# Causal attention on one core: value products moved between the two score pairs of a step, and six banks for the first row maxima

### What does this kernel compute?

```python
def _L1_attn_ref(x, Wq, Wk, Wv, Wo):     # 16 heads of 16, b = 4, s = 1024
    q, k, v = ...                         # x @ W.T, by head
    scores = jnp.einsum('bhqd,bhkd->bhqk', q, k) / jnp.sqrt(jnp.float32(HD))
    rel = (jnp.arange(s)[None, :] - jnp.arange(s)[:, None]).astype(jnp.float32)
    scores = scores - (m * rel)[None]     # m: a slope for each head
    scores = jnp.where(causal_mask[None, None], scores, -jnp.inf)
    attn = jax.nn.softmax(scores, axis=-1)
    out = jnp.einsum('bhqk,bhkd->bhqd', attn, v)
    out = out.transpose(0, 2, 1, 3).reshape(b, s, d)
    return out @ Wo.T
```

### What does the change do?

In each step the value products of the step before go between pair 0 and pair 1. For quads 1 and 2 those of the last step go into step 0 of the next unit. While a call of `attend` has no scores, the maxima use six banks instead of three, and the first scores wait until all maxima of the first two units are reduced.

```diff
+        def max_ring(unit):
+            return BANKS if unit is not None else 2 * BANKS
+        def ends_late(quad):
+            return quad in (1, 2)
...
                         pe.wait_ge(s_top_in[quad], 64 * (b + 1))
+                        if isinstance(u, int) and u == 0:
+                            pe.wait_ge(s_reduced, REDUCES * LAG)
...
                     def maxima(n, p):
                         first = HEADS * n + SLOTS * p
-                        if not (isinstance(mu, int) and mu == 0 and first + SLOTS <= BANKS):
-                            tile = first + SLOTS - BANKS
+                        ring = max_ring(unit)
+                        if not (isinstance(mu, int) and mu == 0 and first + SLOTS <= ring):
+                            tile = first + SLOTS - ring
...
-                        outs = [banks[:, MAX_BANK + (first + slot) % BANKS, :] for slot in range(SLOTS)]
+                        outs = [banks[:, MAX_BANK + (first + slot) % ring, :] for slot in range(SLOTS)]
...
-                    def mix(n):
+                    def mix(n, quad=unit and unit[1]):
+                        u = 4 * unit[0] + quad
...
                                 maxima(n, p)
-                        if unit is not None and n:
-                            mix(n - 1)
-                    if unit is not None:
+                            if p == 0 and unit is not None:
+                                if n:
+                                    mix(n - 1)
+                                elif ends_late(quad - 1):
+                                    mix(STEPS - 1, quad - 1)
+                    if unit is not None and not ends_late(quad):
                         mix(STEPS - 1)
...
-                                    dve.tensor_reduce(out, banks[:, MAX_BANK + (HEADS * n + h) % BANKS,
+                                    dve.tensor_reduce(out, banks[:, MAX_BANK + (HEADS * n + h) % max_ring(unit),
```

### What did one profiled run look like?

How to read it: one execution, slowest core, us unless ns; L and a number is a source line. 1 busy time by engine, 2 the same in 40 slices (tenths; PEclk the granted TensorE clock), 3 DMA queues, 4 the chain that set the end, 5 groups by cost and what they waited for, 6 DMA issues and landing times. The chain is left out here.

```text
span 1787.9 us, 27076 instructions
## 1 busy us (share of the span) xinstructions
PE 1424.6 (80%) x8729; PEld 969.9 (54%) x8729; DVE 1143.4 (64%) x2445; ACT 773.8 (43%) x1318; POOL 514.4 (29%) x571
## 2 busy tenths in 40 slices
PE   2797887757897999854678887888888887738997
PEld 2464545435785888843344364436544643336776
DVE  4677878673344576446777855785677672256886
ACT  2333333213463333130155654665556556445552
POOL 1341516044212455410002111211221122115664
PEclk9987878768998999975599978997889789668999
DMA  4000000009750000078034222422252200010001
GB/s 141 0 1 1 1 0 0 1 1 191 148 133 1 1 1 1 1 170 122 2 104 64 37 37 102 68 37 37 95 73 37 37 1 2 1 49 1 25 23 48
DMA packets 80666, 80.14 MB, mean 45 GB/s; under 512 B 51376, under 2 KB 66528, under 8 KB 77472
## 3 DMA queue, kind: packets, MB, share of 16 engines
q1 hardware_dynamic: 61504, 69.27, 18.5%
q10 hardware_dynamic: 17856, 8.65, 2.5%
q0 software_dynamic: 1184, 0.70, 0.6%
HBM read 56.43 MB, written 20.97 MB: 43 GB/s over the span
## 5 line engine op out<-in xcount | busy, mean ns | idle before, releaser
L1879 ACT ACTIVATE d_prob<-banks 128x512 f32<-128x512 f32 x576 | 313.0, 596 | 287.5 <-PE banks L1698 276.8
L1999 DVE TENSOR_REDUCE d_top<-banks 128x1 f32<-128x512 f32 (+3 forms) x512 | 277.7, 585 | 124.7 <-PE banks L1730 88.3
L2094 POOL TENSOR_SCALAR_AFFINE_SELECT d_prob<-d_prob 128x256 f32<-128x256 f32 (+1 forms) x320 | 116.1, 363 | 609.7 <-ACT d_prob L1879 602.1
L1698 PE MATMUL banks<-d_queries,d_keys 54*128 54x512 f32 (+3 forms) x768 | 163.1, 465 | 68.5 <-ACT d_prob L1879 58.0
L1716 PE MATMUL banks<-d_keys,d_queries 52*128 52x512 f32 (+3 forms) x768 | 162.2, 464 | 62.8 <-DVE d_top L1999 28.4
L1745 PE MATMUL banks<-d_prob,d_value 128*17 128x512 f32 (+3 forms) x1536 | 180.1, 576 | 0.7 <-POOL d_prob L2094 0.7
L1698 PEld LDWEIGHTS banks<-d_queries,d_keys 54*128 54x128 f32 x768 | 75.6, 217 | 183.7 <-ACT d_prob L1879 146.4
L1716 PEld LDWEIGHTS banks<-d_keys,d_queries 52*128 52x128 f32 x768 | 79.2, 227 | 108.1 <-DVE d_top L1999 55.8
L1999 DVE TENSOR_REDUCE d_top_late<-banks 128x1 f32<-128x256 f32 (+3 forms) x256 | 113.0, 483 | 23.9 <-PE banks L1730 23.9
L1281 POOL TENSOR_TENSOR b_h_lo<-b_act_ring,b_h_hi 128x512 fp32r<-128x512 f32 x64 | 84.5, 1331 | 86.5 <-DVE b_h_hi L1264 86.5
L2426 POOL TENSOR_TENSOR f_square<-f_relu 128x512 f32<-128x512 f32 x64 | 85.4, 1360 | 75.6 <-ACT f_relu L2305 75.4
(11 more groups left out here) (356 smaller groups left out, 3456.8 us busy)
## 6 DMA issues: line engine op xcount, KB each, us to landing
d_keys<-d_scratch SPq DMA_DIRECT2D x93, 128.0 KB, 6.3
d_queries<-d_scratch SPq DMA_DIRECT2D x93, 128.0 KB, 8.0
d_scratch<-d_part_hi SPq DMA_DIRECT2D x32, 256.0 KB, 2.2
d_scratch<-d_part_lo SPq DMA_DIRECT2D x32, 256.0 KB, 2.3
c_raw_b<-in_L_ffn_fc_B_dram SPq DMA_DIRECT2D x20, 256.0 KB, 5.6
c_raw_a<-in_L_ffn_fc_A_dram SPq DMA_DIRECT2D x20, 256.0 KB, 3.6
x<-in_L_attn_x_dram SPq DMA_DIRECT2D x4, 1024.0 KB, 9.3
out_dram<-x SPq DMA_DIRECT2D x8, 512.0 KB, 2.9
```

The costliest lines, as they stand in the source:

```text
L1698: last = pe.matmul(banks[:, S_BANK + (first + slot) % BANKS, off:off + G - at], keys[rows, quad, p, kt * P:(kt + 1) * P], queries[rows, qu ...
L1879: act.activation(prob[:, n % PROBS, h, :], banks[:, S_BANK + i % BANKS, :], ACT.Exp)\
L1999: dve.tensor_reduce(out, banks[:, MAX_BANK + (HEADS * n + h) % BANKS, off * P:(off + width) * P], AX_X, ALU.max, negate=True)\
L2094: pool.affine_select(out=tri, in_=tri, pattern=pattern, compare_op=ALU.is_ge, fill=0.0, base=0, channel_multiplier=-1).then_inc(s_causal, 1)
```

### How long did it take before?

| | |
|---|---|
| median of three runs | 1799.15 us (1793.7 to 1809.16) |
| the profiled execution | 1789.66 us, span 1787.9 us, mean granted clock 0.848 |
| busy in the span | PE 1424.6 us (80%), DVE 1143.4 (64%), ACT 773.8 (43%), POOL 514.4 (29%) |
| exponentials, L1879 | 313.0 us busy, 596 ns of one, 287.5 us idle before them |
| scores, L1698 | 163.1 us busy, 68.5 us idle before them, 58.0 of it for ACT |
| value products, L1745 | 180.1 us busy, 0.7 us idle before them |

### What did the forecast say?

TensorE and VectorE taking turns bound the first maxima; waits for ScalarE and VectorE, the mixed units. The sum 13 + 15 + 10 - 4 = 34 us was taken as 30, giving 1769 us, range 1752 to 1786.

### What happened to the run time?

Change in run time: -2.9%.

| | before | changed |
|---|---|---|
| first comparison, median | 1804.16 us (1793.7 to 1810.66, 4 runs) | 1750.74 us (1742.85 to 1756.45, 4 runs) |
| second comparison, median | 1797.25 us (1791.85 to 1805.31, 7 runs) | 1758.96 us (1754.51 to 1763.28, 4 runs) |

The change makes the kernel faster: ratio 0.9706, 95% interval 0.964 to 0.9772, and in the second comparison 0.9784, 0.9744 to 0.9823. So 53 us and 38 us were measured; the profiled execution of the changed kernel took 1751.46 us. Of the 29 executions of the kernel before that stand beside the first four experiments, three in a slower state of the chip (1815.0 to 1816.0 us) are left out, and the median of the other 26 is 1796.50 us.

A forecast was written before the change was run, and what follows sets the result against it.

The forecast's parts named there:

- Six banks for the first maxima: First two units, maxima alone: six banks hide most of some 17 us of idle time and small operations, giving 13 us.
- the work of a unit on VectorE: First two units: VectorE's reductions were put at 24.4 us for a unit and 48.8 us for two.
- 2.5 us for small operations and the turning of the maxima: First two units: about 2.5 us that six banks would not hide, as the turning holds up both engines.
- 1.5 us of later first scores: After the first two units: the new wait ahead of the first scores costs about 1.5 us.
- Plain steps gain nothing: Mixed units: the wait for ScalarE, 0.52 us in a plain step, only moves behind pair 1; almost nothing gained.
- 15 us from steps in which VectorE held up pair 1: Mixed units: such steps gain about 0.4 us each, three in a unit over 13 units, 15 us.
- 10 us from the late ends: Ends of quads 1 and 2: ScalarE's 2.23 us gap shrinks to about 1, saving 1.2 us eight times, 10 us.
- 4 us in the last two units: Last two units: without maxima to cover the triangle work, they lose about 4 us.
- GpSimd holding up the value products: Ahead of pair 1: early value products wait 0.5 us in five steps of 16 units, 40 us; slower had chance 0.04.

The follow-up runs named there:

- the first four experiments: Six banks alone, 1777.12 us; value products between the pairs alone, 1789.90; that with late ends, 1776.01; kernel before with added matmuls in its last two units, 1788.81.

### Why was the prediction wrong?

The forecast was 1769 us, in a range of 1752 to 1786: a gain of about 30 us. Measured were 1750.74 us, a gain of 53 us and 1.3 us outside the range, and, in a later comparison of the same two kernels, 1758.96 us, a gain of 38 us.

**The main cause of the gain** is in two parts of about the same size. With the six banks alone the kernel went from 1796.5 to 1777.1 us, 19.4 us; with the two moves of the value products alone (between the pairs, and at the ends of quads 1 and 2 into the next unit) to 1776.0, 20.5 us (by the ratios on record 16 and 20 us). Together they add up (ratio 0.9784, against 0.980 for the product of the parts). Two steps of the prediction failed: the price of the six banks was too small, and the gain of the moves was put down to removed waits, with nothing for TensorE's clock.

**Six banks for the first maxima: mechanism right, size too small.** Predicted 13 us, measured 19.3 in the trace (66.46 to 47.12 us for the first two units) and 19.4 by the medians. The term that failed is the work of a unit on VectorE. It was taken as 24.4 us, 48.8 for two, from the sum of durations, but consecutive reductions overlap at their ends: sixteen of 128x512 in a row take 9.65 us, 0.60 us each, while one shows 0.68 (the mean of 320). With six banks the reductions of both units kept VectorE busy for 44.9 us, 22.4 for a unit. The Trainium skill, page "Perfetto Trace Analysis", section "Optimizing Scalar/DVE Operations", says that profiled latency counts a data-access overhead of which the write-acknowledgement half overlaps with the next instruction. The merged row agrees in that reductions overlap, with 0.60 us against 0.68. Of what was held back from the sum, 2.5 us for small operations and the turning of the maxima was about right (some 2.2 us are left of the 47.12). For the 1.5 us of later first scores nothing can be read: the unit that follows took 34.5 us in the kernel before and 35.2 to 40.3 us in the four traces with six banks, at clocks from 0.70 to 0.87.

**Plain steps gain nothing: held.** The wait for the exponential moved from pair 1 to pair 0 and stayed (0.52 to 0.46 us).

**15 us from steps in which VectorE held up pair 1, and 10 us from the late ends, less 4 us in the last two units: the sum came out (20.5 us against 21), its reason did not, so the match is luck.** The forecast put some 2.4 us of removed waits into a plain unit, a unit with no normalisation beside it (three waits of 0.4 us and one late end of 1.2). At the same granted clock of 1.00 such a unit went from 31.3 to 30.8 us, 0.5 us. ScalarE's gap at a unit's end did close as forecast, from 2.23 to 1.17 us, and the waits for VectorE's reductions fell from 22.2 to 10.7 us over all units with maxima and scores. But new waits came in, 12.3 us for the turned maxima and 8.2 us for GpSimd, and TensorE's idle time in these units went from 84.6 to 89.3 us. The gain was in its busy time, 519.1 to 498.3 us for the same 3892 matmuls. The move between the pairs alone was even 0.2 us worse in a plain unit (31.5 us), and there the last value products of a unit waited 1.14 us for GpSimd; its whole gain was 0.25% (6.6 us by the medians), with an interval that has zero in it. The late ends added to it took 0.65 us off a plain unit and 13.9 us off the median; where the most of these 13.9 us lie, the profiles do not show, as the units with maxima and scores took 594.4 us without the late ends and 594.6 with them. The loss of 4 us in the last two units did not show: 64.5 us before, 64.4 with both moves, and with added matmuls in their gaps, at clocks of 0.97 and 1.00, 53.5 with the old order and 51.8 with the new.

**What the sum left out is TensorE's clock.** In three executions with the old order (the kernel before, the one with the six banks alone, the kernel before with the gaps of its last two units filled) twelve plain units took 31.3 to 34.7 us at granted clocks of 0.85 to 1.00, only three of them at 1.00; in four executions with both moves all sixteen took 30.6 to 30.9 us at 1.00. The means are 33.1 and 30.8 us: of 2.3 us, 0.5 are waits and 1.8 come with the clock. That the new order is what keeps the clock in the units with maxima is read from these traces and was not isolated, since all eight banks are in use there and no matmul could be added beside them; why it does so stays open. For the last two units a test shows that gaps between the matmuls can bring the lower level: useless score matmuls in the gaps of the kernel before, which shorten no other work, took these units from 64.5 us at 0.72 to 53.5 us at 0.97, and the whole kernel from 1796.5 to 1788.8 us; in the changed kernel from 64.4 us at 0.67 to 51.8 us at 1.00, and the whole from 1759.0 to 1743.2 us.

The Trainium skill, page "TensorE: Matmul & The Clock Gate", section "A second HAM failure mode: psum-queue depth-cycling", describes a related case: a TensorE that idles briefly between groups of matmuls while it cycles through PSUM banks goes back and forth between its two clock levels and loses throughput. The trace agrees in part: with a ring of three banks and waits of 0.68 and 0.96 us between the scores, the clock fell from 1.00 to 0.50 in the second step of the last unit, and a step went from 2.61 to 4.04 us. There it did not go back and forth but stayed at 0.50 to the end of the attention, and no run here shows whether the cycling through the banks has a part in it.

**Why 53 us at first and 38 later** is known only in part. The same instructions took 54.07 us in the last two units of one execution of the first comparison (clock 0.93) and 64.41 in one of the second (0.67); the other executions have no profile by stages. In the first comparison the four runs of the kernel before also had a median of 1804.2 us, where 26 runs of it beside the experiments had 1796.5. How often an execution keeps the clock in the last two units was not measured.

**GpSimd holding up the value products**, the rival that would have made the kernel slower, is there but small: 13.5 us of waits in all, against the 40 us that it was put at.

### What carries over to other kernels?

Where an engine's order is changed to fill waits, compare a stretch before and after at the same granted clock first; what is left after that is the waits' worth, and the rest is the clock's. A stretch of TensorE that is thin in matmuls can cost more than its own waits: here the lower level, once there, held to the end of the attention. A few useless matmuls into a free bank are a cheap test of that; here 36 of them took 12.6 us off the profiled last two units and 15.8 us off the median. And take an engine's pace from merged rows of back-to-back instructions, not from the sum of their durations.

### What was not expected of the hardware?

- Added work made the changed kernel faster: with 36 more matmuls its last two units went from 64.4 to 51.8 us.
- The lower level held from the second step of the last unit to the end of the attention in the kernel before, some 30 us with value products in every step.
- With unchanged instructions the last two units took 54 us in one execution and 64 us in another, at granted clocks of 0.93 and 0.67.
- Through the stage with maxima alone the clock was 0.50 to 0.54 in every profile, with three banks and with six.
